# Stage 2's first units interleaved with stage 1 one iteration earlier

### What does this kernel compute?

```python
h = patch_embedding(x)                       # three convolutions, mean, + position
h = h + ssm(layernorm(h))                    # diagonal complex state space model over time
h = h + gated_expert(layernorm(h))           # one expert of 16 per sequence, chosen by its mean
h = h + gated_linear_attention(layernorm(h)) # q, k, a, v; s = a*s + k v^T along time
h = h + switch_ffn(layernorm(h))             # 16 experts, capacity int(1.2*N/16), by token
```

### What does the change do?

`stages` runs 15 iterations of `first` alone, then four pairs, so that unit 0 of stage 2 enters behind the last iteration that has a convolution. The TensorE stream's waits for stage 1 are moved to match: `std2_ready` from the second to the third iteration of `second`. The first two levels' tiles of unit 0 (`near_first(0)`) move from the end of iteration 1 to the start of iteration 2, and the first half of unit 1's expert tiles from the end of iteration 0 into iteration 1.

```diff
--- before.py
+++ after.py
@@ -238,12 +238,12 @@
 
 
 
-            for u in range(U):
+            for u in range(U - 1):
                 first(u, u % 2)
-            for u in range(3):
-                first(U + u, u % 2)
+            for u in range(4):
+                first(U - 1 + u, (U - 1 + u) % 2)
                 second(u, u % 2)
-            for u in range(3, U + 4):
+            for u in range(4, U + 4):
                 second(u, u % 2)
 
         def live(u, k=0):
@@ -627,6 +627,17 @@
                                        qq[:, c + size:c + 2 * size], start=True, stop=True)
                 return mm
 
+            def near_first(n):
+
+                need(pe, "qs_ready", n + 1)
+                need(pe, "k_ready", n + 1)
+                need(pe, "q_ready", n + 1)
+                kn = k[n % 2][:, :, :].rearrange("p b t -> p (b t)")
+                qn = q[n % 2][:, :, :].rearrange("p b t -> p (b t)")
+                for b in range(BU):
+                    near_level(0, b, kn, qn)
+                    near_level(1, b, kn, qs[n % 2]).then_inc(s["lv1"], 1)
+
             def second(u, par):
 
                 w, v_, y = u - 1, u - 2, u - 3
@@ -638,11 +649,12 @@
                 if u == 1:
                     need(pe, "u1_ready", U)
                     need(pe, "vin_ready", U)
-                    need(pe, "std2_ready", U)
                     need(pe, "fold_dve", 3)
                 if u == 2:
+                    need(pe, "std2_ready", U)
                     need(pe, "h1", U)
                     need(pe, "u2_ready", U)
+                    near_first(0)
                 kf = k[vp][:, :, :].rearrange("p b t -> p (b t)")
 
                 def level(n, size):
@@ -679,8 +691,8 @@
                         mm = pe.transpose(bk[6][:, m * P:(m + 1) * P], u3t[:, m, :], const("ident"))
                     mm.then_inc(s["u3T"], 1)
                 level(1, 2)
-                if u == 0:
-                    expert_ffn(0, 0)
+                if u < 2:
+                    expert_ffn(u, 0)
                 if live(u):
                     expert_ffn(u, 1)
                 if live(w):
@@ -712,7 +724,7 @@
                     need(pe, "far_placed", v_ * 3)
                     need(pe, "h3", v_)
                 level(5, 32)
-                if live(u + 1):
+                if live(u + 1) and u > 0:
                     expert_ffn(u + 1, 0)
                 level(6, 64)
                 if live(y):
@@ -731,15 +743,8 @@
                                        start=False, stop=(m == NT - 1), skip_group_check=True)
                     mm.then_inc(s["ranks"], 1)
                 gate(1, u - GATE_2)
-                if live(w):
-                    need(pe, "qs_ready", w + 1)
-                    need(pe, "k_ready", w + 1)
-                    need(pe, "q_ready", w + 1)
-                    kw = k[wp][:, :, :].rearrange("p b t -> p (b t)")
-                    qw = q[wp][:, :, :].rearrange("p b t -> p (b t)")
-                    for b in range(BU):
-                        near_level(0, b, kw, qw)
-                        near_level(1, b, kw, qs[wp]).then_inc(s["lv1"], 1)
+                if live(w) and w > 0:
+                    near_first(w)
                 if live(v_):
                     need(pe, "grown", v_ * LV + 7)
                     if live(w):
```

### What did one profiled run look like?

One profiled execution on the slowest core, in us unless ns is written; L12 is line 12 of the kernel. 1 busy time (PEld: TensorE's weight loads), 2 busy tenths in 40 slices (PEclk: granted clock), 3 DMA queues, 4 the chain that ended last, 5 costly groups with the idle time before them and its releaser, 6 DMA issues.

```text
span 570.5 us, 14453 instructions
## 1 busy us (share of the span) xinstructions
PE 426.1 (75%) x5258; PEld 308.3 (54%) x5258; DVE 400.7 (70%) x1567; ACT 281.3 (49%) x633; POOL 253.8 (44%) x370
## 2 busy tenths in 40 slices
PE   1799999999998689888988888889875447445200
PEld 1566665666664366666666666666654146434100
DVE  5967666577666468999999999999996419353500
ACT  1132333423323488878888888888973313111000
POOL 5001101111050222457587777674445607777773
PEclk9799999999999889999999999999996769676555
DMA  5043122121120000011111111110100164111000
GB/s 181 18 165 93 46 55 85 47 92 47 47 65 1 10 11 16 18 37 46 46 40 41 41 39 39 40 38 27 29 25 23 37 202 153 44 33 38 11 16 1
DMA packets 26726, 29.14 MB, mean 51 GB/s; under 512 B 5287, under 2 KB 21269, under 8 KB 26400
## 3 DMA queue, kind: packets, MB, share of 16 engines
q1 hardware_dynamic: 21872, 23.37, 13.4%
q0 software_dynamic: 4352, 4.47, 2.7%
q10 hardware_dynamic: 432, 0.38, 0.2%
HBM read 15.06 MB, written 17.69 MB: 57 GB/s over the span
## 4 chain that ended last, share of the span: by engine, by line
PE 36%; DVE 21%; ACT 16%; POOL 12%; issue 10%; DMA 3%; SPq 0%; DVEq 0%
POOL out L475 11%; PE pair L517 4%; PE pair L617 4%; PE pair L577 3%; PE pair L626 3%; DVE state L1180 3%; PE pair L570 3%; ACT L883 3%; PE pair L607 3%; PE pair L589 2%; PE pair L581 2%; PE pair L608 2%; PE pair L748 2%; ACT plain L877 2%; ACT std L832 2%
## 5 line engine op out<-in xcount | busy, mean ns | idle before, releaser
L457 POOL DMA_INDIRECT slots<-pay,slot x64 | 73.9, 1155 | 23.5 <-issue 13.4
L403 POOL TENSOR_TENSOR qs<-xin 128x248 f32<-128x248 f32 x16 | 12.2, 761 | 135.5 <-DMA xin<-in_x 135.5
L475 POOL DMA_INDIRECT out<-res,u x56 | 54.9, 981 | 30.7 <-issue 16.4
L617 PEld LDWEIGHTS pair<-qs,k 128*32 128x32 f32 x2560 | 30.1, 112 | 54.3 <-DVE near L1252 52.0
L415 POOL TENSOR_SCALAR h<-h,gbias 128x235 f32<-128x235 f32 x32 | 32.9, 1029 | 54.6 <-DMA wsel<-in_we 49.0
L617 PE MATMUL pair<-qs,k 128*32 128x32 f32 x2560 | 39.4, 199 | 17.2 <-DVE near L1252 16.5
L659 PE MATMUL pair<-u,wqka 128*128 128x470 f32 x96 | 49.4, 599 | 0.7 <-ACT u L862 0.7
L778 PE MATMUL pair<-wexp_c,ut 128*128 128x128 f32 x128 | 25.4, 361 | 27.1 <-DVE res L1422 26.5
L1422 DVE SCALAR_TENSOR_TENSOR res<-pair,u 128x128 f32<-128x128 f32 x56 | 15.8, 344 | 42.0 <-DMA out<-res,u 23.7
L1235 DVE TENSOR_TENSOR qs<-qs,prod 128x256 f32<-128x256 f32 x96 | 38.5, 401 | 5.3 <-PE pair L617 3.1
L1241 DVE TENSOR_TENSOR k<-k,prod 128x256 f32<-128x256 f32 x96 | 39.6, 412 | 0.0
(11 more groups left out here) (261 smaller groups left out, 1217.4 us busy)
## 6 DMA issues: line engine op xcount, KB each, us to landing
slots<-empty SPq DMA_DIRECT2D x12, 393.0 KB, 3.6
xin<-in_x SPq DMA_DIRECT2D x15, 248.0 KB, 2.9
u<-slots SPq DMA_DIRECT2D x14, 262.0 KB, 4.0
wsel<-in_we SPq DMA_DIRECT2D x32, 64.0 KB, 1.9
out<-plain SPq DMA_DIRECT2D x16, 128.0 KB
out<-plain SPq DMA_DIRECT2D x16, 107.0 KB
wexp<-in_wexp SPq DMA_DIRECT2D x1, 1024.0 KB, 4.8
bexp<-in_bexp SPq DMA_DIRECT2D x1, 1024.0 KB, 6.8
```

Source lines behind the costliest of these rows:

```text
L457: pool.indirect_dma_start(out=slots, out_offset=bass.IndirectOffsetOnAxis(ap=slot[z % PAYS][:, m:m + 1], axis=0), in_=pay[z % PAYS][:, m, ...
L475: pool.indirect_dma_start(out=out, out_offset=bass.IndirectOffsetOnAxis(ap=rows[e][:, m, P + 2:P + 3].bitcast(I32), axis=0), in_=res[e % R ...
L617: mm = pe.matmul(near_at(n, b)[32 * g:32 * g + 32, m * 32:m * 32 + 32], kk[:, at:at + 32], qq[:, at:at + 32], start=True, stop=True)
```

### What were the times without the change?

| | |
|---|---|
| time, median of 3 runs | 576.95 us (576.32 to 577.03) |
| time of the profiled execution | 572.48 us |
| its span, first to last instruction | 570.5 us |
| busy: TensorE, VectorE, ScalarE, GpSimd | 426.1, 400.7, 281.3, 253.8 us |
| share of the chain that ended last: TensorE, VectorE, ScalarE, GpSimd, issue | 36%, 21%, 16%, 12%, 10% |
| mean granted TensorE clock | 0.903 |

### What was expected?

The prediction took the hand-over to bound the kernel: no engine is full, and in-order VectorE carries a 26.7 us path. Terms: -2.4 us overlap + 0.6 + 0.8 = -1.0 us, giving 575.9 us, between 573.0 and 578.7.

### Did it help?

New time over old: 1.0074, so slower.

| | before | after |
|---|---|---|
| median, four executions of each | 576.63 us | 580.12 us |
| ratio, 95% interval | | 1.0074 [1.005, 1.0098] |
| profiled execution, its span | 572.48, 570.5 us | 580.08, 578.0 us |
| mean granted TensorE clock over the span | 0.903 | 0.902 |

The change made the kernel slower. Executions of one kernel differ: of 31 of the kernel before on one chip, 30 lay between 571.08 and 577.27 us, and the one at 579.96 us counts as slow and is not among those compared. The changed kernel, taken again beside before on another chip, had 577.73 against 575.43 us, 2.3 us by the medians; the ratio of 1.0051 [1.0029, 1.0074] makes it about 2.9 us. The two profiled spans differ by 7.5 us, and the traces show that only part of this belongs to the change.

The account below looks back on a forecast made before the run.

Parts of the forecast that it names:

- Overlap wins 1.0 us net: Hand-over: TensorE and ScalarE begin unit 1 2.4 us before VectorE is free; less 0.6 and 0.8 us, -1.0 us.
- Unit 0's norm stays on the path at its own price: VectorE, hand-over: the norm moves ahead of the 9.35 us stretch; its 2.06 us stay, as VectorE waits in order.
- The first draining iteration (the first of stage 1 without a convolution) keeps its 9.35 us: VectorE, 183.17 to 192.52 before: the 9.35 us stretch, with unit 0's norm ahead of it, had no change in the sum.
- Unit 0's level work keeps its length: Start of stage 2: no change in the sum; outside it, low clock behind the sparse chain loses about 3 us, for 578.5.
- a gain of 2 us that unit 1 might have: Unit 1's work in the hand-over: if it escapes TensorE's low clock, 2 us more are won, outside the sum.

### Why was the prediction wrong?

The cause. The change made the kernel 0.5 to 0.7% slower (577.73 against 575.43 us, ratio 1.0051 [1.0029, 1.0074]; at first 580.12 against 576.63) because TensorE falls to the low granted clock in two stretches of the hand-over instead of one, and both lie on the path. The hand-over is VectorE's time from the last operation of the last full stage 1 iteration to unit 2's level work. The two stretches cost 1.76 and 2.31 us; the one before the change cost at least 1.2 us. With 14 matmuls that nobody reads put into TensorE's waits, the clock stayed at 1.00, the hand-over fell from 56.9 to 52.86 us (54.0 before the change), and the kernel took 574.2 us against 574.62 (ratio 0.9992 [0.9963, 1.002]).

Step by step:

- *Overlap wins 1.0 us net, as TensorE and ScalarE begin unit 1 earlier.* Right in mechanism, though the number that seems to bear it out is only partly overlap: unit 15's last chain and unit 1's work together took 13.34 us instead of 15.27. With TensorE's waits filled in both orders they took 13.35 and 14.07, so the overlap is worth 0.72 us at most, and at least 1.2 of the 1.93 us are the low clock that left this stretch. Unit 1's work, from its first cast to the next h sum, took 6.86 us, although VectorE waits 1.35 us in it for a matmul that stands behind unit 2's expert tiles. Unit 15's chain ran at the high clock, 4.81 us from its h sum to its last product instead of 5.69; it took the same 4.81 in the old order with the waits filled.
- *Unit 0's norm stays on the path at its own price, now ahead of the first draining iteration.* Right: with the operation ahead of it 3.34 us against 3.29.
- *The first draining iteration (the first of stage 1 without a convolution) keeps its 9.35 us.* This step failed: the sum put any change of this stretch at nothing. It took 11.88. With the norm of unit 0 in front, VectorE's h sum came later, TensorE idled 2.02 us ahead of the centring that waits for it, and the next matmuls of 470 columns took 1.93 and 1.90 us where the one in unit 15's chain took 1.06. At the full clock the iteration took 10.12 us: 1.76 of the 2.53 us are the clock. The other 0.77 us fit ScalarE's program order, since unit 0's normalising (1.65 us) runs ahead of the iteration's squares: moved behind them, with the waits not filled, it let the first matmul behind the squares begin 0.67 us earlier. That kernel's hand-over was no shorter all the same (57.20 us), as the low clock then reached further, into unit 1's tiles.
- *Unit 0's level work keeps its length, with the low clock as the way to the other side.* That way is what happened, and it was left out of the sum: the level iteration took 14.32 us instead of 11.91. It was priced at about 3 us; filled, the iteration took 12.01, so the clock was worth 2.3. Of the 2.4 us of difference 0.1 is left for everything else, the moved channel sum included.

Together: -1.93 + 0.05 + 2.53 + 2.41 = +3.06 us in the traces, where -1.0 was forecast. The forecast took the clock as a gain of 2 us that unit 1 might have (it had at least 1.2: its expert tiles took 0.39 us a group, not 0.64) and as a loss for unit 0, each outside the sum, and did not ask what the clock would be in the first draining iteration. A low stretch was not taken away; it moved, and there was one more.

The Trainium skill's page "TensorE: Matmul & The Clock Gate" says under "What's actually happening" that "the default state is throttled, and activity releases the throttle". The traces agree: the granted clock over 8 us was 0.59 in both stretches behind sparse work, and 1.00 in the same stretches once the waits were filled.

What stays open: what the full clock alone would be worth in the old order. The same 14 matmuls there kept the clock at 1.00, but four of them delayed by 0.8 us a matmul that was due, the first draining iteration grew by 1.15 us, and the kernel took 575.77 against 574.62 us. Its hand-over was 54.15 us; without the 1.15 us it would be 53.0, by estimate, against 52.86 for the new order with the waits filled. So at the full clock the two orders may well be equal, and what the filled new order has over the kernel before would be clock and not overlap; no run shows this directly.

### What carries over to other kernels?

When work is interleaved to hide a latency chain, list what TensorE does ahead of each stretch that lies on the path, in the new order: here the idle time was not removed with the overlap, it moved, and the matmuls behind it paid for it in the clock. The 1.9 us won in one stretch, of which 0.7 us at most were overlap, were paid with 4.1 us of low clock in two others, and a few matmuls without a reader, put where TensorE waits anyway, bought those back; where some stood ahead of a matmul that was due, they took 1.15 us back of the 1.5 they gave. And a gain in one stretch is overlap only as far as it remains when the clock is the same on both sides.

A difference of profiled spans is not the effect of a change until it is cut into stretches: of 7.5 us here, 3.0 were the hand-over, 1.0 lay ahead of the change, and some 4 in later units were not there in the next trace of the same kernel.

### What did the runs show of the hardware?

The same group of expert tiles took 0.38 to 0.39 us at granted clock 1.00 and 0.63 to 0.64 at the low clock, the matmul of 470 columns 1.06 and 1.90; tile matmuls of 32 columns lost less, 0.46 us against 0.66 for 32 of them. Executions of the unchanged kernel spread from 571.08 to 577.27 us on one chip, at one core (30 of 31), and its four first ones only from 576.29 to 577.03. The units of the steady state vary too: from unit 7 to unit 15 they took 118.0 and 114.9 us in two traces of the same changed kernel.
